# Layer-1 attention of a two-layer fused kernel: value projection folded into the output weights, context used as the value side

## The diff under test

At the start, Wv of all 8 value heads is loaded into the tile of wqkv, and all of Wo into the tile `work` (2 MB). In layer 0's attention TensorE transposes the 8 blocks of Wv and multiplies each with the two blocks of Wo of its group (`fold`, 8 plain fp32 matmuls of 512 columns); ScalarE copies seven of the products out of PSUM and VectorE one. The 8 products are stored to DRAM (`vo_d`) and loaded one by one in layer 1 where Wo was loaded. The context is transposed once (8 blocks of 128 x 128) and split in high and low parts, which stand in for V in every step. `values` handles both heads of a step in one set of 6 matmuls of 512 columns, and is called once for each step, ahead of the transposes of its first head. The load of `gu_sb` moves behind the attention of layer 1. The diff, cut to its core ("..." marks what is left out):

```diff
@@ -80,6 +80,7 @@
     score_d = nc.dram_tensor("score_d", [NT, E0, P], F32).ap()
     rows_d = nc.dram_tensor("rows_d", [T + P, ROW], F32).ap()
     y_d = nc.dram_tensor("y_d", [K1 * T, D], F32).ap()
+    vo_d = nc.dram_tensor("vo_d", [KVH, C, 2 * D], F32).ap()
     y_first = nc.dram_tensor("y_first", [P, D], F32).ap()
     y_quarters = y_d.rearrange("(k r) d -> k r d", k=K1)
 
...
         Qh, Ql = (over(f"Q{h}", [HD, 2, 2 * S], "Sb", i * T) for i, h in enumerate("hl"))
-        Vh, Vl = (over(f"V{h}", [P, B, 2 * HD], "Sb", (2 + i) * T) for i, h in enumerate("hl"))
+        Vh, Vl = over("Vh", [P, B, 2 * C], "gu_sb"), over("Vl", [P, B, 2 * C], "G0")
+        wv_all = wqkv_sb[:, :, :].rearrange("p u n -> p (u n)")[:, 0:KVH * HD].rearrange("p (g e) -> p g e", g=KVH)
+        wvT = wo_sb[:, :, :].rearrange("p u n -> p (u n)").rearrange("p (g c) -> p g c", g=KVH)
+        vo = work[:, 2 * T:6 * T].rearrange("p (g n) -> p g n", g=KVH)
+        ctxN = SHR[:, 4:8, :].rearrange("p j d -> p (j d)")
         PrTh = over("PrTh", [P, 2, 2 * S], "attT")
         OTh, OTl = over("OTh", [HD, 2, 2 * S], "att"), over("OTl", [HD, 2, 2 * S], "w2_sb")
         w2e_sb = w13_sb[0:IH, :, :, :]
...
             sp.dma_start(X[:, 4:8, :], x_tiles[:, 4:8, :]).then_inc(s_xin[1], 16)
+            sp.dma_start(wv_all, wqkv1[:, :, 5 * HD:6 * HD].rearrange("g p n -> p g n")).then_inc(s_wv, 16)
+            sp.dma_start(vo, wo1.rearrange("g p n -> p g n")).then_inc(s_wv, 16)
             sp.dma_start(gains[:, 0:2], g_xattn.partition_broadcast(P)).then_inc(s_gain, 16)
             sp.dma_start(gains[:, 2:4], g_ffn.partition_broadcast(P)).then_inc(s_gain, 16)
             sp.dma_start(gate0_sb[:, :, :], gate0T).then_inc(s_g0, 16)
...
             sp.dma_start(gate1_sb[:, :, :], gate1T).then_inc(s_g1, 16)
-            sp.dma_start(gu_sb[:, :, :], guT).then_inc(s_gu, 16)
             for c, (c0, m) in enumerate(SHC):
                 sp.dma_start(sd_sb[0:m, c, :], sdT[c0:c0 + m, :]).then_inc(s_gu, 16)
 
 
-            sp.dma_start(wqkv_sb[:, 0, :], wqkv1[0]).then_inc(s_wqkv, 16)
-            sp.dma_start(wo_sb[:, 0, :], wo1[0]).then_inc(s_wo, 16)
+            sp.wait_ge(s_wvT, 2)
+            sp.dma_start(wqkv_sb[:, 0, 0:QK], wqkv1[0][:, 0:QK]).then_inc(s_wqkv, 16)
+            sp.wait_ge(s_voE, KVH - 1)
+            sp.wait_ge(s_vo7, 1)
+            sp.dma_start(vo_d.rearrange("g p n -> p g n"), vo).then_inc(s_vod, 16)
 
 
             sp.wait_ge(s_S0s, 1)
...
 
+            sp.wait_ge(s_vod, 16)
+            sp.dma_start(wo_sb[:, 0, :], vo_d[0]).then_inc(s_wo, 16)
+
...
 
+            sp.wait_ge(s_PV, B * KVH)
+            sp.dma_start(gu_sb[:, :, :], guT).then_inc(s_gu, 16)
             for h in range(2):
                 sp.wait_ge(s_xn, 3 * NT + 4 * (h + 1))
                 sp.dma_start(rows_d[h * 4 * P:(h + 1) * 4 * P, 0:D].rearrange("(j p) d -> p j d", p=P),
...
 
+            pool.wait_ge(s_vh, 1)
+            pool.tensor_tensor(Vl[:, :, :].rearrange("p b n -> p (b n)"), ctxN, Vh[:, :, :].rearrange("p b n -> p (b n)"),
+                               ALU.subtract).then_inc(s_vl, 1)
+
             def split13(e, buf, par):
                 pool.wait_ge(s_w13h, e + 1)
...
                                bias=bqk_sb[:, i // 2:i // 2 + 1]).then_inc(s_qke, 1)
+            act.wait_ge(s_wvT, 2)
+            copy(wvT[:, 4:8, :].rearrange("p g c -> p (g c)"), bank[7][:, :], s_wvE)
             copy(ctxh[:, :], ctxT_sb[:, :], s_ch)
+
+            def fold_evac(g):
+                act.wait_ge(s_vo, g + 1)
+                copy(vo[:, g, :], bank[6 + g % 2][:, :], s_voE)
 
             def exp0(b):
                 act.wait_ge(s_nm0, b + 1)
...
                     exp0(b + 2)
+                    fold_evac(b)
+                    if b == 1:
+                        for h in range(2):
+                            act.wait_ge(s_cn, h + 1)
+                            copy(ctxN[:, h * 512:h * 512 + 512], bank[6 + h][:, :], s_cnE)
+                elif b == 2:
+                    fold_evac(2)
+                    fold_evac(3)
+                    act.wait_ge(s_cnE, 2)
+                    copy(Vh[:, :, :].rearrange("p b n -> p (b n)"), ctxN, s_vh)
+                else:
+                    fold_evac(4)
+                    fold_evac(5)
 
 
             def x_first(half):
...
-            def out_evac(n, b, hh):
-                act.wait_ge(s_PV, n + 1)
-                copy(OTh[:, b % 2, hh * S:(hh + 1) * S], bank[(3, 7)[hh]][:, 0:S], s_Oh)
+            def out_evac(m, b):
+                act.wait_ge(s_PV, m + 1)
+                copy(OTh[:, b % 2, :], bank[3][:, :], s_Oh)
 
             def group(g, first=False, last=False):
...
+            dve.wait_ge(s_wvT, 1)
+            dve.tensor_copy(wvT[:, 0:4, :].rearrange("p g c -> p (g c)"), bank[6][:, :]).then_inc(s_wvE, 1)
 
             def max0(b):
                 dve.wait_ge(s_en, b + 1)
...
             ln_variance(1)
+            dve.wait_ge(s_vo, KVH)
+            dve.tensor_copy(vo[:, 7, :], bank[7][:, :]).then_inc(s_vo7, 1)
 
 
             xt_evac(1, 0)
...
             def kvq_evac(m, b):
-                dve.wait_ge(s_kv_h, 3 * m + 3)
+                dve.wait_ge(s_kv_h, 2 * m + 2)
                 rest(Kl[:, b % 2, :], bank[4][:, 0:S], Kh[:, b % 2, :], s_kv)
-                rest(Vl[:, b, :], bank[4][:, S:2 * S], Vh[:, b, :], s_kv)
                 rest(Ql[:, b % 2, :], bank[5][:, :], Qh[:, b % 2, :], s_kv)
 
             def mask_max(n, p, b, tally):
...
-            def out_rest(n, b, hh):
-                dve.wait_ge(s_Oh, n + 1)
-                head = slice(hh * S, (hh + 1) * S)
-                rest(OTl[:, b % 2, head], bank[(3, 7)[hh]][:, 0:S], OTh[:, b % 2, head], s_O)
+            def out_rest(m, b):
+                dve.wait_ge(s_Oh, m + 1)
+                rest(OTl[:, b % 2, :], bank[3][:, :], OTh[:, b % 2, :], s_O)
 
             def x3_stats(m, b):
                 x3(m, b)
...
                             inverse_sum(n + 1, (hh + 1) % 2)
-                        if not (first and b == 0):
-                            out_rest(n - 2, b - 1, hh)
                         if not (last and b == B - 1):
                             mask_max(n + 2, hh, (b + 1) % B, tally)
+                        if hh == 0 and not (first and b == 0):
+                            out_rest(m - 1, (b - 1) % B)
                         if hh == 1 and not (last and b >= 2):
                             kvq_evac(m + 2, (b + 2) % B)
                         dve.wait_ge(s_PTh, n + 1)
...
+            pe.wait_ge(s_const, 13)
+            pe.wait_ge(s_wv, 32)
+            for g in range(KVH):
+                last = turn(bank[6 + g // 4][:, (g % 4) * C:(g % 4 + 1) * C], wv_all[:, g, :], ident[:, :])
+                if g % 4 == 3:
+                    last.then_inc(s_wvT, 1)
+
+            def fold(g):
+                if g >= 2:
+                    pe.wait_ge(s_voE, g - 1)
+                mm(bank[6 + g % 2][:, :], wvT[:, g, :], vo[:, g, :], start=True, stop=True).then_inc(s_vo, 1)
+
             pe.wait_ge(s_qke, 4)
             energy(0)
             energy(1)
-            pe.wait_ge(s_const, 13)
+            pe.wait_ge(s_wvE, 2)
             ln_turn(0, 0)
             ln_turn(0, 1)
             att_turn(0)
             energy(2)
+            xt_wait(0, 1)
+            fold(0)
             att_turn(1)
             energy(3)
-            xt_wait(0, 1)
+            fold(1)
             attend(0)
             attend(1)
+            for h in range(2):
+                pe.wait_ge(s_voE, h + 1)
+                for b in range(2 * h, 2 * h + 2):
+                    for c in range(2):
+                        last = turn(bank[6 + h][:, ((b % 2) * 2 + c) * C:((b % 2) * 2 + c + 1) * C],
+                                    ctxT_sb[:, b * S + c * P:b * S + (c + 1) * P], ident[:, :])
+                last.then_inc(s_cn, 1)
             att_turn(2)
+            pe.wait_ge(s_cnE, 1)
+            fold(2)
+            pe.wait_ge(s_cnE, 2)
+            fold(3)
             attend(2)
             att_turn(3)
+            fold(4)
+            fold(5)
             attend(3)
+            fold(6)
+            fold(7)
 
 
 
...
+            pe.wait_ge(s_voE, KVH - 1)
             ln_turn(1, 0)
             gates0(0)
             pe.wait_ge(s_e0, 2 * B)
             pe.wait_ge(s_xbl, 1)
             up0(0, 0, 0, first=True)
             pe.wait_ge(s_x1, 4)
+            pe.wait_ge(s_vo7, 1)
             ln_turn(1, 1)
             gates0(1).then_inc(s_lg0, 1)
...
                 if not first:
-                    pe.wait_ge(s_kv, 3 * m)
+                    pe.wait_ge(s_kv, 2 * m)
                 tok = slice(b * S, (b + 1) * S)
                 key = slice(4 * HD, 5 * HD)
                 mm3(bank[4][:, 0:S], wqh[:, key], wql[:, key], ctxh[:, tok], ctxl[:, tok])
-                for c in range(2):
-                    mm(bank[4][:, S + c * HD:S + (c + 1) * HD], ctxT_sb[:, b * S + c * P:b * S + (c + 1) * P],
```

(48 more changed lines are left out.)

## The program it belongs to

```python
def _L1_xattn_ref(text_hidden, vision_tokens, vision_mask, Wq, Wk, Wv, Wo):
    N_HEADS, N_KV_HEADS, HEAD_DIM, D_TEXT, D_VISION = 16, 8, 128, 256, 128
    q = (text_hidden @ Wq).reshape(B, T_text, N_HEADS, HEAD_DIM).transpose(0, 2, 1, 3)
    k = (vision_tokens @ Wk).reshape(B, T_vis, N_KV_HEADS, HEAD_DIM).transpose(0, 2, 1, 3)
    v = (vision_tokens @ Wv).reshape(B, T_vis, N_KV_HEADS, HEAD_DIM).transpose(0, 2, 1, 3)
    k = jnp.repeat(k, GROUPS, axis=1); v = jnp.repeat(v, GROUPS, axis=1)
    scores = jnp.einsum('bhtd,bhsd->bhts', q, k) / scale
    attn = jax.nn.softmax(jnp.where(mask, scores, -jnp.inf), axis=-1)
    out = jnp.einsum('bhts,bhsd->bhtd', attn, v)
    return out.transpose(0, 2, 1, 3).reshape(B, T_text, N_HEADS * HEAD_DIM) @ Wo

x = x + tanh(g_xattn[0]) * L0_xattn(layernorm(x), ctx_1024, ...)
x = x + tanh(g_ffn[0]) * L0_ffn(layernorm(x), ...)          # 8 experts, top 2, and a shared one
x = x + tanh(g_xattn[1]) * _L1_xattn_ref(layernorm(x), ctx_1024, ...)
x = x + tanh(g_ffn[1]) * L1_ffn(layernorm(x), ...)          # 64 experts, top 6, and a shared one
```

## The kernel as it stood

| | before |
|---|---|
| median of 3 runs | 682.67 us (681.25 to 688.0) |
| the profiled execution's own time | 681.18 us |
| its span | 679.3 us |
| TensorE matmul busy (PE) | 560.7 us, 83% |
| VectorE busy (DVE) | 409.5 us, 60% |
| ScalarE busy (ACT) | 281.2 us, 41% |
| GpSimd busy (POOL) | 288.9 us, 43% |
| mean granted TensorE clock | 0.927 |
| moved by DMA | 63.38 MB, mean 93 GB/s |

### Profiler output for the unedited kernel

How to read it: one execution, slowest core, us unless ns; L and a number is a source line. 1 busy time by engine, 2 the same in 40 slices (tenths; PEclk the granted TensorE clock), 3 DMA queues, 4 the chain that set the end, 5 groups by cost and what they waited for, 6 DMA issues and landing times.

```text
span 679.3 us, 13339 instructions
## 1 busy us (share of the span) xinstructions
PE 560.7 (83%) x3667; PEld 489.6 (72%) x3667; DVE 409.5 (60%) x1444; ACT 281.2 (41%) x741; POOL 288.9 (43%) x351
## 2 busy tenths in 40 slices
PE   5767999946999999999999987817788888887880
PEld 2555888836999999999999975516677666766640
DVE  4647545565787888878887776762244444443446
ACT  3314353315666676676666641102122222222120
POOL 6023555422424244343434220204667777777520
PEclk9867999977999999999999997866789999999985
DMA  8000672000101001010100001303667777776476
GB/s 289 35 1 20 158 141 88 0 0 0 40 2 41 22 17 39 0 39 0 39 0 0 2 0 63 89 0 91 186 192 232 219 234 223 235 228 206 128 226 209
DMA packets 48700, 63.38 MB, mean 93 GB/s; under 512 B 8202, under 2 KB 35917, under 8 KB 48672
## 3 DMA queue, kind: packets, MB, share of 16 engines
q1 hardware_dynamic: 42400, 47.68, 23.8%
q0 software_dynamic: 6272, 15.35, 7.1%
HBM read 54.24 MB, written 10.85 MB: 96 GB/s over the span
## 4 chain that ended last, share of the span: by engine, by line
PE 56%; DVE 14%; DMA 12%; issue 11%; POOL 3%; ACT 1%; SPq 1%; DVEq 1%; POOLq 0%; ACTq 0%
PE bank L1243 14%; PE bank L1245 12%; PE bank L1244 12%; DMA Sb<-rows_d,idx_now 5%; DMA G<-rows_d,idx_now 5%; PE bank L1479 4%; PE bank L1340 4%; PE bank L1316 2%; PE bank L1470 2%; PE bank L1461 2%; DMA work<-y_d 2%; DVE work L1160 2%; PE bank L1422 1%; DVE yw L1090 1%; POOL y_d L548 1%
## 5 line engine op out<-in xcount | busy, mean ns | idle before, releaser
L499 POOL TENSOR_SCALAR Pr<-Pr,rs,flag 128x256 f32<-128x256 f32 x128 | 69.8, 555 | 122.1 <-DVE rs L951 122.1
L1090 DVE TENSOR_SCALAR yw<-bank,gate_of 128x256 f32<-128x256 f32 x64 | 30.9, 484 | 93.2 <-PE bank L1479 93.2
L548 POOL DMA_INDIRECT y_d<-yw,dest x64 | 65.3, 1020 | 36.8 <-issue 17.2
L1470 PEld LDWEIGHTS bank<-gT,w_sb 128*88 128x88 f32 x512 | 65.7, 165 | 7.9 <-ACT gT L755 1.7
L1479 PE MATMUL bank<-w_sb,hT 88*128 88x256 f32 x256 | 70.7, 401 | 0.8 <-DVE yw L1090 0.8
L1470 PE MATMUL bank<-gT,w_sb 128*88 128x128 f32 x512 | 70.4, 283 | 0.9 <-ACT gT L755 0.9
L687 ACT ACTIVATE Pr<-Sm,nmx 128x256 f32<-128x256 f32 x128 | 64.3, 506 | 10.7 <-DVE nmx L946 7.5
L759 ACT ACTIVATE hT<-bank 88x256 f32<-88x256 f32 x64 | 24.3, 379 | 94.4 <-PE bank L1470 87.6
L579 ACT ACTIVATE PrTh<-bank 128x512 fp32r<-128x512 f32 x64 | 39.2, 613 | 39.6 <-PE bank L1340 39.6
L943 DVE CUSTOM_DVE_ANT_0 Sm<-bank,maskb 128x256 f32<-128x256 f32 x128 | 49.2, 422 | 9.5 <-PE bank L1245 8.0
L1479 PEld LDWEIGHTS bank<-w_sb,hT 88*128 88x128 f32 x256 | 46.2, 201 | 5.5 <-issue 1.2
(11 more groups left out here) (223 smaller groups left out, 1690.0 us busy)
## 6 DMA issues: line engine op xcount, KB each, us to landing
w_sb<-in_w SPq DMA_DIRECT2D x64, 176.0 KB
w_sb<-in_w SPq DMA_DIRECT2D x64, 160.0 KB
work<-y_d SPq DMA_DIRECT2D x24, 256.0 KB, 4.5
Sb<-score_d SPq DMA_DIRECT2D x8, 512.0 KB, 10.6
wqkv_sb<-in_wqkv SPq DMA_DIRECT2D x8, 384.0 KB, 3.0
w_sb<-in_w SPq DMA_DIRECT2D x9, 256.0 KB, 7.6
wo_sb<-in_wo SPq DMA_DIRECT2D x8, 256.0 KB, 3.1
w_sb<-in_w SPq DMA_DIRECT2D x9, 128.0 KB, 6.6
```

What stands on the lines that cost most here:

```text
L499: pool.tensor_scalar(Pr[:, p, c, :], Pr[:, p, c, :], rs1[:, p, c:c + 1], flag[:, b:b + 1], ALU.mult, ALU.mult).then_inc(s_P, 1)
L548: pool.indirect_dma_start(y_d, bass.IndirectOffsetOnAxis(ap=dest[u % RING][:, 0:1], axis=0), yw[u % RING][:, :], None, bounds_check=K1 * T ...
L1470: last = mm(bank[2 + u % 2][0:IH, i * CAP:(i + 1) * CAP], w1_sb[:, u % RING, c, i * IH:(i + 1) * IH], gT[:, u % 2, c * CAP:(c + 1) * CAP], ...
```

## A guess before measuring

The prediction took TensorE to set the pace in layer 1's attention, busy 34.80 of 35 us. From 682.7 us it took 15 for layer 1 and added 6 for layer 0: 673.7, predicted as 674 us, range 667 to 682.

## On the chip

Slower: a run takes 1.2% more time than it did.

| | before | after |
|---|---|---|
| median | 681.96 us (4 runs, 675.13 to 688.0) | 685.47 us (4 runs, 684.08 to 690.85) |
| ratio | | 1.0116, 95% interval 1.0069 to 1.0163 |
| span of the profiled execution | 679.3 us | 684.0 us |
| TensorE busy | 560.7 us | 548.1 us |
| VectorE busy | 409.5 us | 396.1 us |

The kernel became slower by 1.2%, although TensorE has 12.6 us less to do and VectorE 13.4 us. The ratio and its interval compare the faster executions of each kernel alone, so they are not the quotient of the two medians (1.005).

What follows compares the result with a forecast made beforehand.

Steps and rivals of the forecast that it cites:

- layer 1 wins 0.50 us in each of 32 steps, less 1 us in all for waits: Layer 1's attention: TensorE loses 0.50 us of work a step, 16 us, less 1 us for waits, so 15 us won.
- V's 0.44 us: Layer 1's attention: dropping the two fp32 products that form V saves TensorE 0.44 us in a step.
- 6 products at 0.23 us replaced 12 at 0.12: Layer 1's value product: 6 matmuls of twice the width, estimated at 0.23 us, replace 12 at 0.12, 0.06 us less.
- the 1 us for all waits: Layer 1's attention: waits in the new order were taken to cost 1 us over all 32 steps.
- a wait of 0.4 us in each step for the second head's low part would give 686 us: Layer 1's value product, strongest opposing case: 0.4 us waits lose 13 of 16 us, kernel 686 us; no chance of its own.
- layer 0 costs 6 us: Layer 0's attention: folds, transposes and 2.5 MB of earlier loads were taken to put 6 us on the path.
- some 9 us of TensorE: Layer 0: 8 folds, 6.8 us at full clock, and 16 transposes add some 9 us of TensorE work.
- the engine's idle time swallow a third of it: Layer 0: TensorE, busy 17.55 of 25 us, was to absorb part of the added 9 us in its waits.
- The GpSimd split of the context ahead of a layernorm: Layer 0: GpSimd's split of the context, ahead of a layernorm, was named among the costs, with no size of its own.

## Review

### Why the prediction was wrong

It said 674 us: layer 1's attention 15 us shorter, layer 0 6 us longer. The measured kernel takes 685.47 us, 1.2% more than before. Both terms were wrong, in the same direction.

**The main cause.** The change loses in two stages. Forming Wv times Wo in layer 0 put 14.1 us on the path in the changed kernel's trace (10.9 to 14.1 us in four kernels with that part). Layer 1's attention, which should pay for it with 15 us, won 3.4 us, because one value product for both heads, at one later place in each step, makes TensorE wait for ScalarE and VectorE in every step. With the heads taken apart again and everything else left as changed, the kernel took 672.98 us (ratio to before 0.9885, interval 0.9836 to 0.9934): a loss of 1.2% becomes a gain of 1.2%, with layer 0's loss still in it. With the layer-0 part put into the kernel before by itself it took 697.25 us (ratio 1.0289, interval 1.0207 to 1.0372).

**That layer 1 wins 0.50 us in each of 32 steps, less 1 us in all for waits: this step failed.** The products themselves went as said: V's 0.44 us left TensorE, and 6 products at 0.23 us replaced 12 at 0.12. But a step went only from 7.65 to 7.50 us. What failed is the 1 us for all waits: TensorE now stands still in each step (10.2 us in 27 steps by the profile's waits, where it was 0.6 us before), ahead of the scores of the first head, until VectorE has written Q's low part. Before, the value products of both heads, 1.5 us together, lay between the projection of Q (its last product at 295.79 in the kernel before) and those scores (300.01). The change moved them behind the scores:

```profile
295.79 0.28 PE L1245 MATMUL bank<-XTh,wql 128*128 128x256 f32 x1
295.90 0.28 PE L1243 MATMUL bank<-PrTh,Vh 128*128 128x256 f32 x1
...
297.67 0.36 PE L1243 MATMUL bank<-PrTh,Vh 128*128 128x256 f32 x1
...
300.01 0.39 PE L1243 MATMUL bank<-Kh,Qh 128*128 128x256 f32 x1
```

Nor is it only that place: with Q's low part written earlier, the wait moved to the value product (8.1 us in 27 steps, for the second head's low part), a step took 7.42 us, and the kernel 685.62 us. The trace of that kernel shows why. The joint product can start only when both heads' probabilities are split in high and low parts, and its copy opens ScalarE's list of the next step, so the stages close a ring, from one value product through ScalarE and VectorE to the next, of 7.3 us, which no engine's busy time shows. With one product for each head a step took 6.94 us, and the wait was gone. The terms had been read from TensorE's row alone, since it was the busiest engine; that held in the old order only.

**That a wait of 0.4 us in each step for the second head's low part would give 686 us: the size of the wait was right, the place was not, and that the time fits is luck.** In the changed kernel the wait was for Q's low part; the one that was named appeared only when Q's low part was written earlier. The 686 us were worked out with 6 us for layer 0. In the trace layer 0 lost 14 us, layer 1 won 3.4 us, and the last stage happened to be 5.9 us shorter than in the profile of the kernel before.

**That layer 0 costs 6 us: mis-sized, it was 14.1 us in the trace** (last residual sum at 53.8 instead of 39.7 us; the same program ended at 50.6, 51.2 and 53.6 us in three other kernels). With the fold and its loads left out, the way from the first scores to the last sum took 26.5 us, against 32.8 in the changed kernel and 25.0 before it. The work was sized well (some 9 us of TensorE), the mistake was to let the engine's idle time swallow a third of it and to put the loads at next to nothing. Two parts, both in the trace:

- 6.35 us ahead of the first scores (21.05 instead of 14.70). TensorE waited for Wo (18.25), although the transposes behind that wait need only Wv; and ScalarE waited 16.46 us (7.51 before) for two gains of 1 KB, which had been issued behind the 2 MB load, with the copies for the scores behind that wait in its program. With the gains issued first and Wo waited for ahead of the first fold, the scores started at 15.79 and the last sum of layer 0 came at 47.6 us. The Trainium skill's page "DMA: Bandwidth & Descriptors", section "Queues, rings and completion order", states that each DMA engine consumes descriptors in ring order. By that rule a small load starts behind the bytes ahead of it, and the trace agrees: the second gain landed 8.8 us after its issue, 5.7 before. The page "TensorE: Matmul & The Clock Gate" of the Trainium skill, section "Architectural detail: the array is 16× 32×32, not 1× 128×128", states that ScalarE's queue is strictly first in, first out; the trace agrees, ScalarE's copies started 0.11 us after the tanh of the gains did.
- 7.8 us from there to the last sum, by the run without the fold roughly 6.3 for the fold and 1.5 for the context. Some 6 of them lie in one stretch, from the first transposes of the probabilities to the attention product of the third batch: 15.3 us (28.84 to 44.13) in place of 9.2 (20.81 to 30.05), with four folds and the context's transposes put in. Layer 0's attention is a chain of short stages, scores, maximum, exponential, transposes, product, and TensorE's program is fixed: a fold placed ahead of such a stage delays it unless TensorE would have stood still at that very place for that long. The idle 7.5 us in 25 were in other places. The second half of the context's transposes also waited 2.53 us for ScalarE, which had the copy of a fold behind the exponentials of the fourth batch. That is more than the 2.3 us of waits (0.62 and 1.69) that the same stretch had before.

The GpSimd split of the context ahead of a layernorm, which was counted as a cost, is also in the kernel without the fold, so it is at most a part of the 1.5 us.

**The clock** was not counted, and it moved both ways. From 25 to 50 us the mean granted clock was 0.91 in place of 0.74: the eight products that started at 44.13 took 1.89 us, 3.65 in the kernel before. But TensorE had stood still for 4.06 us ahead of 18.25 and for 1.74 us ahead of 21.05, and the granted clock from 20 to 25 us was 0.50, 1.2 GHz, where it was 1.00 before: the eight products of the first scores took 3.78 us in place of 1.99. What the two are worth at the end of layer 0 is contained in the 14 us and wasn't separated.

### What to carry to other kernels

Taking work from the busiest engine wins its time only if the ring of stages through the other engines is shorter than the new step; follow one value around the whole loop (product, copy, low part, next product) and add it up, before joining two products into one that must wait for the later of its inputs. When work is put into "idle" time of an earlier stage, ask at which instruction the engine is idle: in a chain of short dependent stages an average of 30% idle may hold no place for it. Issue a small load that gates an in-order engine ahead of a large one, and wait for each load where it is used, not for all of them at the first use.

### What the runs showed of the hardware

- The 1 KB load behind a 2 MB load of 2 KB rows held SyncE's issue for 5.00 us, where most issues take 0.43 to 0.51 us. With the gains ahead of the 2 MB load it was the 8 KB load behind it whose issue took 4.66 us, so the time belongs to what stands ahead.
- Plain fp32 products among split fp32r ones cost more than their own time: the first product behind the two of V was followed at 0.20 us, where 0.12 is usual. The transposes, plain fp32 too, show the same 0.20 us behind them (306.32 to 306.52 in the changed kernel).
- Products of 512 columns stand 0.232 us apart and of 256 columns 0.118 at full clock, so joining two saves 0.004 us a pair. From start to start the value products of a step took 1.50 us before and 1.39 in the changed kernel; most of that is one change from transposes to split products less.
- The last stage, the same instructions in each kernel, took from 247.6 to 254.2 us in the profiles of six kernels, and 260.2 us in a seventh, where the granted clock from 500 to 550 us was 0.88. A change of 5 us ahead of it can't be read from one execution's span; the milestones ahead of it can.
